# Attention and convolution kernel: six of thirteen band loads per half move from ScalarE's DMA queue to GpSimd's

### What is the reference?

```python
att = einsum('bhwc,oc->bhwo', x, w_qkv)            # 324 = 4 heads x 9 x 9 logits of a pixel
att = softmax(att.reshape(B, N, HEADS, K2, K2).transpose(0, 2, 1, 3, 4) * scale, axis=-1)
patches = stack([xp[:, di:di + H, dj:dj + W, :] for di in range(3) for dj in range(3)], axis=3)
v = einsum('pij,bnpj->bnpi', w_v, patches.reshape(B, N, K2, C))
v = v.reshape(B, N, K2, HEADS, hd).transpose(0, 3, 1, 2, 4)
out = einsum('bhnpq,bhnqd->bhnpd', att, v)         # 9 outputs of a pixel
...                                                # each added to one of 3x3 neighbours: y
x = x + einsum('bhwc,oc->bhwo', y, w_proj)
```

### What was edited?

The loads for odd j are issued by GpSimd on its own queue, with a semaphore of their own, s_rp: three behind the multiplication `an` of an odd step, and three behind the subtraction that ends a_s. GpSimd waits for y_done and for a_scratch's write ahead of `an` in those steps. TensorE waits for both semaphores. ScalarE issues no band loads any more.

```diff
--- before.py
+++ after.py
@@ -526,6 +526,7 @@
                 s_wa = [sem(f"a_written{k}", c) for k in range(2)]
                 s_rv = [sem(f"vt_loaded{k}", c) for k in range(2)]
                 s_ra = [sem(f"band_loaded{k}", c) for k in range(2)]
+                s_rp = [sem(f"band_by_pool{k}", c) for k in range(2)]
                 s_st = [sem(f"x1_stored{k}", c) for k in range(4)]
 
                 t_done = sem("t_done", c)
@@ -679,7 +680,8 @@
                             s = 4 * i + u
                             if part == 0:
                                 pe.wait_ge(s_rv[slot // 2], 16 * TILES * (it + 1))
-                                pe.wait_ge(s_ra[slot // 2], 16 * JT * (it + 1))
+                                pe.wait_ge(s_ra[slot // 2], 16 * (JT + 1) // 2 * (it + 1))
+                                pe.wait_ge(s_rp[slot // 2], 16 * (JT // 2) * (it + 1))
                                 after(pe, fold_done, s - 4)
                                 after(pe, carry_done, s - 4)
                             for tile in range(CUTS[part], CUTS[part + 1]):
@@ -745,15 +747,6 @@
 
                     @block.scalar
                     def _(act):
-                        def load_bands(i, u, cut):
-                            slot, it = place(i, u, -2)
-                            half = slot // 2
-                            act.wait_ge(s_wa[half], 16 * (it + 1))
-                            av = a_d[half].rearrange("(j t) (q c) -> j q t c", j=JT, q=K2)
-                            for j in range(1, JT, 2)[cut]:
-                                act.dma_start(band[K2 * j:K2 * (j + 1), half, :, j:j + 3, :].rearrange("q t m c -> q t (m c)"),
-                                             av[j]).then_inc(s_ra[half], 16)
-
                         def values_hi(i, u, g):
                             s = 4 * i + u
                             act.wait_ge(v_done, 3 * s + g + 1)
@@ -772,17 +765,12 @@
                                 act.wait_ge(d_done, 2 * s + 2)
                                 ep = e[:, u % 2].rearrange("p r x q -> p (r x q)")
                                 act.activation(ep, ep, ACT.Exp, scale=exp_scale[:, 0:1]).then_inc(e_done, 1)
-                            if u % 2 == 1 and valid(i, u, -2):
-                                after(act, y_done, least(i, s - 4))
-                                load_bands(i, u, slice(0, 4))
                             if valid(i, u, 2):
                                 slot, it = place(i, u, 2)
                                 act.wait_ge(s_xl[slot], 16 * (it + 1))
                                 after(act, x1_done, s - 5)
                             if valid(i, u, 0):
                                 values_hi(i, u, 2)
-                            if u % 2 == 1 and valid(i, u, -2):
-                                load_bands(i, u, slice(4, 6))
                             if valid(i, u, 2):
                                 act.activation(x_keep[:, bass.ds(it % XR, 1), slot].rearrange("p a r c -> p (a r c)"),
                                                x_in[:, slot].rearrange("p r c -> p (r c)"), ACT.Copy).then_inc(keep_done, 1)
@@ -892,6 +880,14 @@
 
                     @block.gpsimd
                     def _(pool):
+                        def load_bands(i, u, cut):
+                            slot, it = place(i, u, -2)
+                            half = slot // 2
+                            av = a_d[half].rearrange("(j t) (q c) -> j q t c", j=JT, q=K2)
+                            for j in range(1, JT, 2)[cut]:
+                                pool.dma_start(band[K2 * j:K2 * (j + 1), half, :, j:j + 3, :].rearrange("q t m c -> q t (m c)"),
+                                             av[j]).then_inc(s_rp[half], 16)
+
                         def step(i, u):
                             s = 4 * i + u
                             if valid(i, u, -7):
@@ -899,12 +895,18 @@
                                 img = it // IPI
                                 sq_p = acc_sq[:, bass.ds(img, 1), :].rearrange("p a c -> p (a c)")
                                 pool.wait_ge(sq_done, 2 * (s - 6))
+                            if u % 2 == 1 and valid(i, u, -2):
+                                slot, it = place(i, u, -2)
+                                after(pool, y_done, least(i, s - 4))
+                                pool.wait_ge(s_wa[slot // 2], 16 * (it + 1))
                             if valid(i, u, 0):
                                 pool.wait_ge(r_done, s + 1)
                                 after(pool, alo_done, s)
                                 pool.tensor_tensor(an[:], e[:, u % 2].rearrange("p r x q -> p r q x"),
                                                    ri[:, u % 2].unsqueeze(2).to_broadcast([P, 2, K2, NPH]),
                                                    ALU.mult).then_inc(an_done, 1)
+                            if u % 2 == 1 and valid(i, u, -2):
+                                load_bands(i, u, slice(0, 3))
                             if valid(i, u, -7):
                                 pool.tensor_tensor(sq_p, sq_p, x1_sq[:], ALU.add).then_inc(stat_done, 1)
                             if valid(i, u, 2):
@@ -917,6 +919,8 @@
                                 pool.wait_ge(ahi_done, s + 1)
                                 pool.tensor_tensor(a_rows(u, 1), an[:].rearrange("p r q (j c) -> p r (q j) c", c=DH),
                                                    a_rows(u, 0), ALU.subtract).then_inc(alo_done, 1)
+                            if u % 2 == 1 and valid(i, u, -2):
+                                load_bands(i, u, slice(3, 6))
                             if valid(i, u, 2):
                                 pool.tensor_copy(rows[:, 0, :, TILES:TILES + W], xv).then_inc(xhi_done, 1)
                                 pool.wait_ge(xhi_done, s + 3)
```

### What does the profiler show before the change?

How to read it: one execution, slowest core, us unless ns; L and a number is a source line. 1 busy time by engine, 2 the same in 40 slices (tenths; PEclk the granted TensorE clock), 3 DMA queues, 4 the chain that set the end, 5 groups by cost and what they waited for, 6 DMA issues and landing times. The chain is left out here.

```text
span 3045.4 us, 158543 instructions
## 1 busy us (share of the span) xinstructions
PE 2741.9 (90%) x64857; PEld 2486.8 (82%) x64857; DVE 2281.3 (75%) x3787; ACT 1503.3 (49%) x2220; POOL 1716.2 (56%) x2324
## 2 busy tenths in 40 slices
PE   7969999998999998999999899999898999959999
PEld 3368888887888888888888788888888888849998
DVE  8967777776777776777777677777777777738888
ACT  3445555554555555555555455555554555513332
POOL 2046666766776666666667666766666666720000
PEclk9979999999999999999999999999999999979999
DMA  6647777777787777777777777777777777737777
GB/s 230 230 123 227 220 222 220 226 221 215 211 230 223 222 222 213 209 225 218 217 214 228 199 226 224 226 212 220 211 215 211 217 223 216 225 102 218 220 220 199
DMA packets 629672, 650.84 MB, mean 214 GB/s; under 512 B 46560, under 2 KB 461220, under 8 KB 625064
## 3 DMA queue, kind: packets, MB, share of 16 engines
q1 hardware_dynamic: 483496, 569.16, 63.2%
q10 hardware_dynamic: 145664, 73.41, 9.8%
HBM read 188.34 MB, written 152.06 MB: 112 GB/s over the span
## 5 line engine op out<-in xcount | busy, mean ns | idle before, releaser
L764 ACT ACTIVATE v_s<-ps_v 128x768 f16<-128x768 f32 x768 | 621.5, 809 | 861.6 <-PE ps_v L662 853.6
L849 DVE TENSOR_TENSOR v_s<-ps_v,v_s 128x768 f16<-128x768 f32 x768 | 734.5, 956 | 413.6 <-ACT v_s L764 396.5
L696 PE MATMUL ps_y<-band,vt 117*64 117x45 f16 (+1 forms) x40960 | 877.6, 205 | 137.6 <-issue 110.6
L696 PEld LDWEIGHTS ps_y<-band,vt 117*64 117x64 f16 x40960 | 812.3, 117 | 205.7 <-issue 126.9
L662 PE MATMUL ps_v<-wv_h,xn 128*128 128x128 f16 x9216 | 924.7, 222 | 32.9 <-issue 22.3
L905 POOL TENSOR_TENSOR an<-e,ri 128x648 f32<-128x648 f32 x256 | 483.6, 1889 | 653.7 <-issue 337.5
L662 PE MATMUL ps_v<-wv_l,xn 128*128 128x128 f16 x4608 | 830.5, 222 | 9.3 <-issue 9.2
L662 PEld LDWEIGHTS ps_v<-wv_h,xn 128*128 128x128 f16 x9216 | 747.3, 99 | 64.9 <-issue 27.1
L662 PEld LDWEIGHTS ps_v<-wv_l,xn 128*128 128x128 f16 x4608 | 457.5, 99 | 39.7 <-issue 17.6
L918 POOL TENSOR_TENSOR a_s<-an,a_s 128x648 f16<-128x648 f32 x256 | 375.9, 1468 | 92.5 <-ACT a_s L797 90.4
L672 PE MATMUL ps_l<-wq_h,xn 128*128 128x324 f16 x1024 | 305.1, 310 | 30.4 <-issue 15.1
(11 more groups left out here) (199 smaller groups left out, 3051.2 us busy)
## 6 DMA issues: line engine op xcount, KB each, us to landing
vt<-v_s SPq DMA_DIRECT2D x1024, 234.0 KB
a_scratch<-a_s SPq DMA_DIRECT2D x128, 648.0 KB, 6.0
vt<-v_s SPq DMA_DIRECT2D x256, 216.0 KB
band<-a_scratch SPq DMA_DIRECT2D x896, 50.6 KB
band<-a_scratch ACTq DMA_DIRECT2D x768, 50.6 KB
xc<-in_x SPq DMA_DIRECT2D x32, 1024.0 KB, 4.8
x_in<-in_x SPq DMA_DIRECT2D x256, 128.0 KB, 4.3
x_scratch<-x_s ACTq DMA_DIRECT2D x256, 128.0 KB, 4.2
```

What stands on the lines that cost most here:

```text
L696: last = pe.matmul(o[:, col:col + hi - lo, r:r + 3], vt[0:KT, slot // 2, t, row, 64 * h:64 * h + 64], win[:, h, l, lo:hi, :], start=tile = ...
L764: act.activation(vp[:, :, :, 0, :], ps_v[(u + g) % 2][:, 0:768].rearrange("p (q h d) -> p q h d", q=3, d=HD), ACT.Copy).then_inc(vhi_done, 1)
L849: dve.tensor_tensor(vp[:, :, :, 1, :], ps_v[(u + g) % 2][:, 0:768].rearrange("p (q h d) -> p q h d", q=3, d=HD), vp[:, :, :, 0, :], ALU.su ...
```

### How long did it take before?

| | |
|---|---|
| median of 3 runs | 3043.73 us |
| profiled execution | 3047.23 us, span 3045.4 us |
| TensorE (PE) busy | 2741.9 us, 90% |
| VectorE (DVE) busy | 2281.3 us, 75% |
| GpSimd (POOL) busy | 1716.2 us, 56% |
| ScalarE (ACT) busy | 1503.3 us, 49% |
| band loads | 896 by SyncE, 768 by ScalarE, 50.6 KB each |
| granted TensorE clock, 1500 to 2000 us | 0.99 |
| DMA share, 1500 to 2000 us | 0.77, 220 GB/s |

### What was expected?

Bound by TensorE, 90% busy, and its loop of waits. 12.7, 4.1, 5.4 and 4.2 us make 26.4 us a pair against 20.2; 6.2 us over 128 pairs, about 790, shaded to 760: 3800 us, range 3420 to 4120.

### Did it help?

Slower: a run takes 26.2% more time than it did.

With the change the kernel takes 3843.58 us (median of 4 runs, 3842.54 to 3846.54) against 3038.69 us before: 1.2625 times as long (95% interval 1.2574 to 1.2675), 805 us more. The profiled execution has a span of 3840.8 us.

What follows compares the result with a forecast made beforehand.

Steps and rivals of the forecast that it cites:

- The stretch from the band products to `an`: From TensorE's band products to the next odd `an`: 12.7 us of the pair's sum, with some waits inside expected to shrink.
- Where the change acts, and which way: At TensorE's wait for the 13 band loads: landing already close to the path, GpSimd's last load at least 1.8 us later.
- the 107 us of waits before: TensorE's idle time ahead of the band products without a recorded releaser, in 105 places, read as waits for the band loads.
- ScalarE's side: Relieving ScalarE is worth little: its issues take 0.33 to 0.45 us beside its arithmetic, and it is only 49% busy.
- The price of an issue on GpSimd: Each load issue may occupy GpSimd itself and delay what follows: taken as 0.9 us, between 0.45 and 1.9 us.
- the term of six issues: GpSimd's six band-load issues in a pair of steps, counted as 5.4 us in the loop's sum.
- The landing: Time for the band load to land, about 4.2 us, after the page's 4.3 us for x_in; 6.2 us at most.
- The pair before: Length of a pair of steps before the change, taken as 20.2 us between two odd `an`.
- The rival: Issues run beside GpSimd's arithmetic, six free loads land in time, half the 107 us goes: 2990 us; faster by over 1%, 0.04.

### Why was the prediction right, and where its terms were off?

**The main cause.** TensorE multiplies by the band only when all 13 loads of it have landed, and with the change the next loads hang, through the logits, the softmax and `an` (GpSimd's multiplication by the reciprocal sum), on that product. This loop takes two steps, a pair; a pair took 19.5 us before. The change put six of the loads into GpSimd's order of work behind `an` and behind a_s of the odd step, so the last one was out 7.4 us after `an` began, where it had been out 1.4 us after it in the step read before, and the loop became 25.4 us in the trace; 6.1 us in each of 128 pairs are 786 of the 805 us. TensorE's idle time ahead of the band products rose from 137.6 to 828.3 us, and in each of 108 pairs looked at the last late load landed 0.04 to 0.20 us before they began. The same six loads on the same queue, issued ahead of `an`, with GpSimd as busy, left the kernel at 3147.82 us, 102 us over the kernel before: it is the place, not the queue, that makes nearly all of the loss. The issues' own time counts because the place puts it into the loop. With the loads at late places on ScalarE's queue and none on GpSimd's, the kernel took 3784.92 us.

**How the 805 us divide.** With just one of ScalarE's loads held back to the end of a_s, and nothing on GpSimd, the kernel lost 294 us. The other terms are differences of means over the middle 108 pairs of the two traces. From the start of `an` to the end of the last issue the change takes 7.42 us and the kernel with the one late load 4.61 us, 2.8 us or 360 us over 128 pairs. That is less than the 3.46 us of the six issues, as with the one late load that stretch also holds GpSimd's wait for ScalarE's half of a_s (0.23 us in a pair looked at) and the lone load's own issue (0.27 us). The last load is there 4.48 us after its issue ends and the lone late one 3.47 us, 1.0 us or about 130 us. The stretch from the band products to `an` is 13.91 us against 13.64 us, about 35 us. With the 294 us these sum to about 820 us, near enough to 805; only the first term is a measured time, the others are estimates from the traces. The fall of the clock is inside these terms (below).

**Where the change acts, and which way.** The prediction said that the landing of the band was already close to the path, and that the new places are later by what precedes them. That held for the change, and its waits show it. That all of the 107 us of waits before were the band's is not shown: with all six loads issued ahead of `an`, TensorE's idle time ahead of the band products was still 135.3 us.

**ScalarE's side.** It was said that taking the issues off ScalarE is worth little, as they ran beside its arithmetic. The trace agrees as far as it goes: ScalarE is busy 1503.3 us before and 1483.9 us after, and even with all six issued by GpSimd ahead of `an` nothing was gained.

**The price of an issue on GpSimd.** It was taken as 0.9 us, between bounds of 0.45 and 1.9 us, and measured 0.58 us: the term of six issues was 5.4 us and is 3.46 us. That an issue occupies GpSimd like an operation of its own was right: the loads stand in its busy time, 443.6 us, and the second half of a_s started 4.28 us after `an` (2013.62 to 2017.90) where it had started 3.14 us after it (1508.43 to 1511.57). By the Trainium skill, "DMA: Bandwidth & Descriptors", section "SWDGE vs HWDGE vs iDMA", a DMA issued from GpSimd has its descriptors written by cores of that engine, one from SyncE or ScalarE by hardware made for it; the profile agrees, as it lists GpSimd's loads as the one software queue (q0 software_dynamic, 36864 packets) and the queues of SyncE and ScalarE as hardware.

**The stretch from the band products to `an`.** It was read as 12.7 us and expected to shrink, since waits in it would vanish. It grew to 13.68 us in the pair shown. TensorE sits idle for about 6.7 us, and then its granted clock is at the lower of its two levels, 1.2 of 2.4 GHz (0.50 in the third row; the windows of the trace after the change, columns: us, busy us of PE, PEld, DVE, ACT, POOL, then the clock, DMA share, GB/s):

```profile
2010.00:2018.00 8.00, 8.00 (x225) 7.55 (x221) 6.41 (x12) 4.97 (x8) 4.89 (x7) 1.00 0.31 78
2018.50:2025.30 6.80, 0.09 (x3) 0.01 (x1) 3.85 (x8) 1.65 (x2) 6.27 (x11) 0.89 0.89 266
2025.30:2029.40 4.10, 4.10 (x98) 4.04 (x99) 0.00 (x0) 0.00 (x0) 1.44 (x2) 0.50 0.75 224
2030.60:2044.70 14.10, 14.10 (x363) 13.21 (x362) 11.02 (x19) 7.77 (x13) 9.30 (x13) 1.00 0.34 95
```

The 80 band products that take 1.66 us at the full clock took 2.35 us there, and the values behind them took 1.89 us (2027.58 to 2029.47) where the same work at the full clock took 1.02 us (2011.43 to 2012.45). With 110 matmuls that nobody reads in the wait, the band products took 1.66 us, the stretch was 12.20 us and the kernel took 3726.63 us, 117 us less. So with the clock up the stretch did shrink against the kernel before, from 12.67 to 12.20 us in the pairs shown (means 13.3 and 12.5), and the clock's fall turned that into growth. The prediction had no term for the clock.

**The landing.** It was taken as 4.2 us from the loads of x and measured 4.28 us in the pair shown. It was not a constant. By the means it was 4.48 us with the change, 3.47 us for one late load, 4.95 us in the run with TensorE kept busy, 4.82 us with the late loads on ScalarE's queue and 5.05 us when all six stood behind `an`, each beside vt's loads from SyncE. The runs do not say what sets it within that span.

**The pair before.** The forecast took the pair before from two multiplications `an` of odd steps, which stood 20.2 us apart; over the stage a pair took 19.5 us. This error made the forecast smaller by 0.7 us a pair. The six issues were taken 1.9 us too long, the stretch with the clock in it 1.0 us too short. So the errors nearly cancelled, and that 3800 us came so close to 3843.58 us is in part luck.

**The rival, that free issues on a third queue would give half of TensorE's 107 us of waits back (2990 us).** It fell on both conditions. The issues are not free, and with the change they do not land in time. Nor did an early place help: the kernel with all six ahead of `an` took 3147.82 us, with as much idle time ahead of the band products as before (135.3 us) and 121.6 us of new waits of TensorE for the rows that GpSimd prepares. That GpSimd's time counts by itself was shown by the kernel before with six more loads from GpSimd that nobody needed: 3390.45 us. In the change this second loop is hidden behind the longer one, as TensorE waited only 6.6 us for those rows.

### What carries over to other kernels?

A transfer belongs where its condition is met and nothing longer stands in front of it in its issuer's order; here one load of 50.6 KB put behind one engine's chain cost 10% of the kernel, and six, issued by GpSimd, cost 26%. Before moving issues to another queue, follow the loop from the consumer back to the issue, add what stands ahead of it there, and compare that with the period rather than with the idle share of the new engine. If an issue takes the engine's own time, put it where that engine waits for something else: the same six issues, 3.45 us a pair, cost 102 us ahead of `an`, and 805 us behind `an` and a_s, where they also made the band late.

### What did the hardware show that was not expected?

- A load of 90 runs of 576 bytes, issued by GpSimd, takes 0.57 us of GpSimd (median of 768), and about 0.63 us when it reads x into 18 partitions of five runs each. The issues on ScalarE's queue take 0.35 us by the median and up to 1.97 us before the change.
- The time of an issue on ScalarE's queue varies: with six late loads there, three issues took 2.37 us, from 1830.73, while SyncE issued DMAs of its own. ScalarE's arithmetic stood still for 4.65 us around them; how much of that the issues cause is not shown.
- Keeping TensorE at work on products that nobody reads gained 117 us of 3844.
